# Second cross attention: one maximum, one sum and one reciprocal for both groups of heads

### Which function is being tuned?

```python
q = (jnp.einsum('bld,ed->ble', x, Wq) + bq).reshape(b, l, h, dh)
kv = (jnp.einsum('bmc,ec->bme', y, Wkv) + bkv).reshape(b, m, h, 2 * dh)
k, v = (kv[..., :dh], kv[..., dh:])
att = jax.nn.softmax(jnp.einsum('blhd,bmhd->blmh', q, k) * scale, axis=2)
out = jnp.einsum('blmh,bmhd->blhd', att, v).reshape(b, l, d)
return jnp.einsum('bld,ed->ble', out, Wo) + bo
...
x = x + _L1_xattn_ref(_layernorm(x, axis=-1), ctx_768, ...)
```

### What was edited?

The maxima of both groups are taken by one reduction over 16 heads into a tile laid out by bank, ahead of both subtractions; both sums by one reduction, which waits for both exponentials; both reciprocals by one operation. The semaphores `maxed`, `summed` and `inverted` become one each. The subtractions, exponentials and multiplications stay one per group.

```diff
--- before.py
+++ after.py
@@ -1698,7 +1698,8 @@
     root, rstd = m.sb("root", [P, TILES]), m.sb("rstd", [P, TILES])
     xn = small[:, 0, :, :]
     xT, qT, aT = (small[:, n, :, :].rearrange("p s (k n) -> p s k n", k=2) for n in (1, 2, 3))
-    mx, sm, rc = (m.sb(n, [P, 2, GROUPS1, GH]) for n in ("mx", "sm", "rc"))
+    mx = m.sb("mx", [P, 2, GH // 2, 2 * GROUPS1])
+    sm, rc = (m.sb(n, [P, 2, GROUPS1, GH]) for n in ("sm", "rc"))
     pr = rooms.of_raw[:, 0:2 * GROUPS1 * HJ].rearrange("p (s g n) -> p s g n", s=2, g=GROUPS1)
     pT = rooms.of_mla[:, 0:2 * GROUPS1 * HJT * P].rearrange("p (s g j n) -> p s g j n", s=2, g=GROUPS1, j=HJT)
     ps_x, ps_o, ps_s, ps_p = rooms.banks[:, 0, :], rooms.banks[:, 1, :], rooms.banks[:, 2:6, :], rooms.banks[:, 6:8, :]
@@ -1709,9 +1710,9 @@
     normed, turned, xT_in, queried, qT_in = (m.sem("normed"), m.sem("turned"), m.sem("xT_in"), m.sem("queried"),
                                              m.sem("qT_in"))
     scored = m.sem("scored")
-    pairs = ("maxed", "shifted", "exped", "summed", "inverted", "weighted", "pturned", "pT_in")
-    maxed, shifted, exped, summed, inverted, weighted, pturned, pT_in = (
-        [m.sem(f"{n}{g}") for g in range(GROUPS1)] for n in pairs)
+    maxed, summed, inverted = m.sem("maxed"), m.sem("summed"), m.sem("inverted")
+    pairs = ("shifted", "exped", "weighted", "pturned", "pT_in")
+    shifted, exped, weighted, pturned, pT_in = ([m.sem(f"{n}{g}") for g in range(GROUPS1)] for n in pairs)
     s_next = H.s_next
     attended, aT_in, projected, biased, added = (m.sem("attended"), m.sem("aT_in"), m.sem("projected"),
                                                  m.sem("biased"), m.sem("added"))
@@ -1824,7 +1825,7 @@
         dve.wait_ge(Q.step, 6)
         combine(0)
         dve.wait_ge(s_aggr, 2)
-        for s in (normed, *maxed, *shifted, *summed, *inverted, added):
+        for s in (normed, maxed, *shifted, summed, inverted, added):
             dve.sem_inc(s, LEAD)
 
         def turn(i, par):
@@ -1846,21 +1847,23 @@
                 for g in range(GROUPS1):
                     dve.wait_ge(exped[g], has(t))
                     dve.wait_ge(weighted[g], two_ago(t))
-                    dve.tensor_reduce(sm[:, s, g, :], pr[:, s, g, :].rearrange("p (h j) -> p h j", j=CTX), AX.X,
-                                      ALU.add).then_inc(summed[g], 1)
-                    dve.wait_ge(summed[g], has(t))
-                    dve.reciprocal(rc[:, s, g, :], sm[:, s, g, :]).then_inc(inverted[g], 1)
+                dve.tensor_reduce(sm[:, s, :, :], pr[:, s, :, :].rearrange("p g (h j) -> p g h j", j=CTX), AX.X,
+                                  ALU.add).then_inc(summed, 1)
+                dve.wait_ge(summed, has(t))
+                dve.reciprocal(rc[:, s, :, :], sm[:, s, :, :]).then_inc(inverted, 1)
+            if live(i - 1):
+                t, s = i - 1, 1 - par
+                dve.wait_ge(scored, has(t))
+                dve.tensor_reduce(mx[:, s, :, :], ps_s[:, :, 0:GROUPS1 * PAIR].rearrange("p a (n j) -> p a n j", j=CTX), AX.X,
+                                  ALU.max).then_inc(maxed, 1)
+                dve.wait_ge(maxed, has(t))
             for g in range(GROUPS1):
                 if live(i - 1):
                     t, s = i - 1, 1 - par
-                    dve.wait_ge(scored, has(t))
                     src = ps_s[:, :, g * PAIR:(g + 1) * PAIR].rearrange("p a (h j) -> p a h j", j=CTX)
-                    dve.tensor_reduce(mx[:, s, g, :].rearrange("p (a h) -> p a h", h=2), src, AX.X,
-                                      ALU.max).then_inc(maxed[g], 1)
-                    dve.wait_ge(maxed[g], has(t))
                     dve.wait_ge(pturned[g], two_ago(t))
                     dve.tensor_tensor(pr[:, s, g, :].rearrange("p (a h j) -> p a h j", h=2, j=CTX), src,
-                                      mx[:, s, g, :].rearrange("p (a h) -> p a h", h=2).unsqueeze(3)
+                                      mx[:, s, :, 2 * g:2 * g + 2].unsqueeze(3)
                                       .to_broadcast([P, GH // 2, 2, CTX]), ALU.subtract).then_inc(shifted[g], 1)
                 if g == 0 and live(i - 5):
                     t = i - 5
@@ -1899,7 +1902,7 @@
             if live(i - 2):
                 t, s = i - 2, par
                 for g in range(GROUPS1):
-                    pool.wait_ge(inverted[g], has(t))
+                    pool.wait_ge(inverted, has(t))
                     v = pr[:, s, g, :].rearrange("p (h j) -> p h j", j=CTX)
                     pool.tensor_tensor(v, v, rc[:, s, g, :].unsqueeze(2).to_broadcast([P, GH, CTX]),
                                        ALU.mult).then_inc(weighted[g], 1)
```

### What does the profiler show before the change?

One profiled execution on the slowest core, in us unless ns is written; L12 is line 12 of the kernel. 1 busy time (PEld: TensorE's weight loads), 2 busy tenths in 40 slices (PEclk: granted clock), 3 DMA queues, 4 the chain that ended last, 5 costly groups with the idle time before them and its releaser, 6 DMA issues. The chain is left out here.

```text
span 945.1 us, 18472 instructions
## 1 busy us (share of the span) xinstructions
PE 793.6 (84%) x6437; PEld 463.7 (49%) x6443; DVE 705.8 (75%) x1060; ACT 574.4 (61%) x1227; POOL 272.8 (29%) x382
## 2 busy tenths in 40 slices
PE   6999876599999999999987499999906788768785
PEld 5788743122222222222236499999905666634453
DVE  4578555999999999999787523443219899988896
ACT  1433233089999999999982246444404465568895
POOL 8344261000000000000000345565314445554430
PEclk9999978589999999999997799999955699996788
DMA  8000003210101110114115612222134000000011
GB/s 234 18 0 0 0 18 117 69 31 12 40 24 27 38 31 25 28 45 128 53 57 188 213 57 72 70 70 74 45 130 129 1 1 0 1 1 1 22 34 34
DMA packets 39502, 50.46 MB, mean 53 GB/s; under 512 B 8744, under 2 KB 31272, under 8 KB 39296
## 3 DMA queue, kind: packets, MB, share of 16 engines
q1 hardware_dynamic: 35616, 39.15, 13.9%
q0 software_dynamic: 3744, 10.23, 3.4%
q10 hardware_dynamic: 64, 0.07, 0.0%
HBM read 34.67 MB, written 12.46 MB: 50 GB/s over the span
## 5 line engine op out<-in xcount | busy, mean ns | idle before, releaser
L1041 DVE TENSOR_REDUCE att_mh<-banks 128x2 f32<-128x1024 f32 x256 | 295.4, 1219 | 14.1 <-PE banks L919 13.8
L1123 ACT ACTIVATE arena<-banks 128x512 f32<-128x512 f32 x512 | 277.1, 596 | 28.1 <-PE banks L940 20.1
L958 PE MATMUL banks<-arena 128*32 128x256 f32 x2048 | 163.6, 392 | 6.7 <-ACT arena L1095 6.7
L919 PE MATMUL banks<-arena 48*128 48x512 bf16 x512 | 104.4, 405 | 16.9 <-DVE att_mh L1041 11.8
L940 PE MATMUL banks<-arena 51*128 51x512 bf16 x512 | 101.8, 392 | 9.2 <-ACT arena L1123 7.0
L958 PEld LDWEIGHTS banks<-arena 128*32 128x32 f32 x2048 | 41.2, 108 | 111.4 <-issue 55.2
L1051 POOL CAST att_mp<-att_mf 128x16 bf16<-128x16 f32 x16 | 3.1, 196 | 303.7 <-DVE att_mf L1010 303.7
L940 PEld LDWEIGHTS banks<-arena 51*128 51x128 bf16 x512 | 25.1, 93 | 117.2 <-ACT arena L1123 108.5
L1643 DVE TENSOR_TENSOR arena<-banks,rw_b 128x256 f32<-128x256 f32 x39 | 16.6, 425 | 84.7 <-PE banks L1457 82.0
L1447 PE MATMUL banks<-arena 128*128 128x128 f32 x624 | 77.4, 278 | 1.8 <-ACT arena L1504 1.5
L1447 PEld LDWEIGHTS banks<-arena 128*128 128x128 f32 x624 | 74.0, 194 | 2.5 <-issue 1.7
(11 more groups left out here) (258 smaller groups left out, 1400.8 us busy)
## 6 DMA issues: line engine op xcount, KB each, us to landing
rw_w<-w_dram SPq DMA_DIRECT2D x8, 512.0 KB, 4.3
arena<-w_dram SPq DMA_DIRECT2D x8, 512.0 KB, 7.0
rw_w<-moe_results SPq DMA_DIRECT2D x8, 512.0 KB, 8.0
qk_parts<-rw_w SPq DMA_DIRECT2D x16, 192.0 KB, 2.4
arena<-qk_parts SPq DMA_DIRECT2D x32, 96.0 KB
X<-x_dram SPq DMA_DIRECT2D x4, 512.0 KB, 8.4
arena<-qk_parts SPq DMA_DIRECT2D x32, 64.0 KB
moe_rows<-arena SPq DMA_DIRECT2D x4, 512.0 KB, 3.4
```

The costliest lines, as they stand in the source:

```text
L919: mm = pe.matmul(ps_m[:, i % 2, side, :], q[rows, g, c, (s % 2) * 512 + t * P:(s % 2) * 512 + (t + 1) * P], k[rows, g, c, half * 512:(half ...
L958: mm = pe.matmul(ps_o[32 * j:32 * (j + 1), at], v[:, s // 2 % SLOTS, w, j, :], e[:, u % E_SLOTS, j, at], start=w == part == 0, stop=w == U ...
L1041: dve.tensor_reduce(mh[:, s % 2, half, :, c, t], ps_m[:, i % 2, :, :], AX.X, ALU.max).then_inc(item_read, 1)
L1123: act.activation(e[:, u % E_SLOTS, j, :], ps_s[:, n % BANKS, :], ACT.Exp).then_inc(step_read, 1)
```

### How long did it take before?

| what | value |
|---|---|
| median of 3 runs | 946.58 us (944.51 to 947.07) |
| the profiled execution | 946.91 us, its span 945.1 us |
| busy over the span: PE | 793.6 us (84%) |
| busy over the span: DVE | 705.8 us (75%) |
| busy over the span: ACT | 574.4 us (61%) |
| busy over the span: POOL | 272.8 us (29%) |
| mean granted PE clock | 0.905 |
| second cross attention, about | 703 to 840 us of the span |

### What happened to the run time?

Run time stayed within half a per cent, down by 0.39%.

The changed kernel took 942.56 us, the median of 6 runs (941.89 to 943.37), against 946.66 us for the kernel before (6 runs, 944.51 to 947.07): ratio 0.9961, 95% interval 0.9950 to 0.9973, about 4 us faster.

A forecast was written before the change was run, and what follows sets the result against it. It took DVE as the bound of the second cross attention, busy 46.80 of 50.77 us in eight turns. About eleven turns giving 6 us and the first turns 2 us made about 8 us: 938.5 us, range 934.5 to 943.

The forecast's parts named there:

- DVE sets the pace: Second cross attention: DVE is busy 46.80 of 50.77 us in eight turns, so removing DVE time should move the end.
- the 0.36 us before the residual addition: Each turn, DVE idles 0.36 us before that addition, for PE's projection; with the second maximum moved ahead, this should vanish.
- a fixed cost of about 0.12 us: Maxima and sums: one operation of 1232 elements instead of two of 616 saves about 0.12 us per merge.
- The merged sum must wait for the second exponential, 0.25 us: Each turn, the one sum starts only after the second exponential ends, which takes back about 0.25 us.
- The forecast of a turn, 0.5 to 0.65 us saved: Per turn: 0.4 - 0.25 + 0.36, roughly 0.5 to 0.65 us saved, the period 5.7 to 5.85 us.
- About eleven such turns give 6 us: Second cross attention: about eleven turns at the shorter period were to give 6 us.
- The first turns, said to be bound by DVE, give 2 us: First turns, with combinations of expert results between: DVE-bound, about 0.35 us saved in each, 2 us together.
- PE permits the shorter turn, but barely: Second cross attention: PE is busy 5.5 us a turn, so it barely permits a period of 5.7 to 5.85 us.

### Why was the prediction wrong?

The main cause of the measured 4 us is two effects of the change that pull against each other. Taking both maxima before the subtractions makes the kernel faster: with this order alone, and every operation kept, it took 937.90 us against 946.38 before, 8.5 us less, of which the traces show 8.0 in this stage. Merging sums and reciprocals takes part of that back: with them put back to one per group, the changed kernel took 938.36 us against 943.02 with them, 4.7 us, of which the traces show 2.7 in this stage. Merging as such, which the change is named for, brought nothing: merged sums on the old order took 946.73 us, the same as before, and merged maxima (938.36 us) did no better than two side by side (937.90 us).

The order pays because the second maximum stood in a loop that set the turn: projection on PE, addition, second maximum and second subtraction on DVE, second exponential and copies of the queries on ACT, scores and again the projection on PE, 6.35 us a round. Moved ahead of the addition, the maximum is out of it, and the turn is as long as DVE's own work: 5.66 us with the order alone, 5.89 with the merged sum and its wait for the exponential.

Point by point:

- DVE sets the pace, so that DVE time taken out moves the end, and the 0.36 us before the residual addition vanishes. The second half is right: in the full turns after the change the addition has no idle time before it. This was the larger part of the order's gain, about 0.4 us of 0.68 a turn. The first half holds only after the change. Before, the loop over the projection set the turn, and DVE had that time to spare: with only sums and reciprocals merged the turn stayed 6.35 us.
- Each merge saves a fixed cost of about 0.12 us, extrapolated from a reduction of 1024 elements (it reads PSUM, as the maxima do; the sums read another tile, `arena`). The size of the merged operations was about right (1.44 us forecast and 1.38 measured for the maximum, 1.42 and 1.436 for the sum), but the reason was not. The fixed cost is paid where the next operation waits for the result of the last one. Two maxima side by side cost 1.40 to 1.43 us without merging, apart about 1.68 us (0.81 or 0.90, and 0.82). The rest of the order's gain, about 0.25 us a turn, is this.
- The merged sum must wait for the second exponential, 0.25 us (the rows that it used give 0.75 - 0.56 = 0.19). Right in kind, too small: the sum started 0.95 us after the last subtraction, not 0.81, since 0.20 us passes between the end of the exponential on ACT and the start of the sum on DVE. It lost 0.39 us and the merging saved 0.21, so the next maximum came 0.18 us later. The forecast of a turn, 0.5 to 0.65 us saved (its terms add up to 0.51; nothing gives the 0.65), became 0.46.
- About eleven such turns give 6 us. There are ten; they gave 4.6.
- The first turns, said to be bound by DVE, give 2 us. This is the step that failed: it is 2.5 of the 3.6 us by which the stage missed the forecast, the full turns are 1.4, and the last turns gave 0.2 that was not forecast. DVE's subtractions did come earlier, by 0.85 us at the last one before the wait for the inverse roots (744.54 - 703.62 against 742.83 - 702.76), but behind them DVE waited for POOL (GpSimd), which computes the roots after its multiplications by the reciprocals, and these the merged sum had delayed: DVE idled 3.40 us there instead of 2.29. The first addition came 0.48 us later than before: 0.26 from POOL, and 0.22 because a second maximum now stands ahead of it in the turn (0.63 us more, less 0.22 for the merged sum and less 0.19 for which it was held before). Even with the order alone the normalisation behind that wait came only 0.76 us earlier. The prediction looked at DVE alone there and did not ask who waits for the reciprocals.
- PE permits the shorter turn, but barely. Right: with the order alone a turn takes 5.66 us with PE busy 43.49 of 45.38 us in eight turns.

Together 4.6 + 0.2 - 0.5 in place of 6 + 2: the stage gave 4.4 us, the runs 4.1, and 942.56 us lies inside the range of 934.5 to 943, close to its upper end. The measured gain is about half of the forecast one.

Two sections of the Trainium skill bear on this. "Perfetto Trace Analysis", section "Optimizing Scalar/DVE Operations", says that grouping into larger operations can improve throughput if the engine is saturated, and that breaking them up may help where the engine is not saturated but causes bubbles on others. DVE was busy 43.74 of 47.06 us in eight turns of the changed kernel, so the first half would have the merged sum pay. The runs do not bear that out: 943.02 us merged, 938.36 split, and on the old order no gain from grouping. The merged sum waits for the later of its two inputs, and POOL for both halves. "VectorE: DVE Perf Modes", section "The DRAIN you can't avoid", reports eight copies taking the same time with a semaphore after each and after the last only. No run here repeats those copies. Where an operation of this kernel waits on the semaphore of the one just before it, there is a cost: 0.82 us from a maximum's start to its subtraction's start, 0.71 from a maximum to an operation that waits for something long done. For such pairs the measurement decides.

What stays open: in their traces, one each, the kernels also differ by 0.3 to 2.8 us in when this stage starts (703.62 us before, 702.76 and 703.28 in two traces of the change, 702.71 sums alone, 701.91 maxima alone, 700.85 order alone), though nothing ahead of it was changed; the two traces of the same changed kernel are 0.5 us apart. The order alone then loses 1.8 us behind the stage (109.7 us from the last addition to the end, 107.9 before). Neither was explained. Nor was a kernel built in which the first turns alone are altered; what failed there is read from traces.

### What carries over to other kernels?

Before merging two operations on a saturated engine, ask who waits for the first half of the result and which input the merged one must wait for: here a sum that cost 0.21 us less started 0.39 later and held up POOL, and through POOL the normalisation. Look for the loop over several engines that sets the turn, and try first to take work out of it by order. Moving an independent operation between one operation and the one that waits for it, and moving work ahead of an operation that is kept waiting, gave all of the gain and more, without one instruction less.

### What did the runs show of the hardware?

- DVE reductions of 616 elements from PSUM last 0.78 us each, but two of them with no dependence between them follow at about 0.71 us; the fixed cost of an operation is partly hidden by an independent follower. A subtraction that waits for the maximum just before it starts 0.81 to 0.90 us after the maximum's start.
- A DVE reduction that waits for an ACT operation started 0.20 us after that operation's end (781.66 to 781.86, 775.73 to 775.93), while a DVE subtraction's end to the start of the exponential on ACT took 0.03 us (774.98 to 775.01). The first of these, on the path in every turn, was not in the forecast.
- In the low-clock stretch near 745 us the two traces of the change had the granted PE clock of 0.50 until about 750 and 748 us, yet the first addition came at 47.56 and 47.55 us of the stage: there PE's clock did not set the pace.
